# GpSimd's two-operand fp32 work on whole tiles, issued as pieces of 256 columns

## The edit

Each two-operand fp32 instruction of GpSimd on 512 or 1024 columns becomes two or four instructions of 256 columns, one behind the other; the work is the same. The semaphores that counted whole tiles now count pieces, so all waits on them are multiplied, and VectorE's own increments of them are raised to match. Two kinds of reader now wait for less than a whole tile: VectorE's sum of the residual waits for two row tiles of four, and its sum for `z` for one row tile. Where a gain pass is followed by a bias pass, all pieces of the first come ahead of those of the second. "last" (bf16 out), the masks, the roots and the two weight splits at the start stay whole.

```diff
--- before.py
+++ after.py
@@ -168,6 +168,7 @@
 }
 
 WARM_UP = 12
+LO_PIECES = 2 * KD
 PV_TILES = {"pv13": (1, 3), "pv2": (2,), "pv0": (0,)}
 BANKS = 3
 UNITS = ["n0", "n1", "n2", "n3", "n4", "n5", "n6", "n7", "n8", "n9"]
@@ -455,18 +456,18 @@
                         load_shift((r + 1) % GROUPS, (r + 1) % 2)
                     if r == 0 and live(rep, -1):
                         if rep == BATCHES:
-                            sp.wait_ge(x_lo, BATCHES)
+                            sp.wait_ge(x_lo, LO_PIECES * BATCHES)
                         elif live(rep, -2):
                             wait_released(sp, it, rep, round_of(rep, "z3"), "z3")
                         sp.dma_start(y_of(rep, -1)[:], x_rows[it - 1]).then_inc(res_loaded, 16)
                     if r == 1 and live(rep, 2):
                         if live(rep, 1):
-                            sp.wait_ge(x_lo, it + 2)
-                            sp.wait_ge(c_lo, it + 2)
+                            sp.wait_ge(x_lo, LO_PIECES * (it + 2))
+                            sp.wait_ge(c_lo, LO_PIECES * (it + 2))
                         load_inputs(it + 2)
                     if r == 1 and live(rep, -2):
                         for u in range(2):
-                            sp.wait_ge(z_ready, 2 * (it - 2) + u + 1)
+                            sp.wait_ge(z_ready, QT * (it - 2) + 2 * u + 2)
                             sp.dma_start(out_rows[it - 2][:, 2 * u:2 * u + 2, :], z[:, 2 * u:2 * u + 2, :])\
                               .then_inc(stored, 16)
                     if live(rep, off) and r == 1:
@@ -506,7 +507,10 @@
 
             def low_part(b, T, raw, high_done, done):
                 pool.wait_ge(high_done, b + 1)
-                nc.gpsimd.tensor_tensor(T[1][:], raw[:], T[0][:].bitcast(fp32), ALU.subtract).then_inc(done, 1)
+                for k in range(KD):
+                    for half in (slice(0, S // 2), slice(S // 2, S)):
+                        nc.gpsimd.tensor_tensor(T[1][:, k, half], raw[:, k, half], T[0][:, k, half].bitcast(fp32),
+                                                ALU.subtract).then_inc(done, 1)
 
             def last_part(it, rep, name):
                 j, c = qk_order(rep).index(name), int(name[1])
@@ -521,13 +525,12 @@
                                         ALU.pow).then_inc(done, 1)
 
             def finish(b, u):
-                rows = z[:, 2 * u:2 * u + 2, :]
-                pool.wait_ge(xhat2_done, 4 * b + 2 * u + 2)
-                nc.gpsimd.tensor_tensor(rows, rows, g2_row[:].unsqueeze(1).broadcast_to([P, 2, D]),
-                                        ALU.mult).then_inc(z_scaled, 1)
-                pool.wait_ge(z_scaled, 2 * b + u + 1)
-                nc.gpsimd.tensor_tensor(rows, rows, b2n_row[:].unsqueeze(1).broadcast_to([P, 2, D]),
-                                        ALU.add).then_inc(z_ready, 1)
+                for t in (2 * u, 2 * u + 1):
+                    pool.wait_ge(xhat2_done, QT * b + t + 1)
+                    nc.gpsimd.tensor_tensor(z[:, t, :], z[:, t, :], g2_row[:], ALU.mult).then_inc(z_scaled, 1)
+                for t in (2 * u, 2 * u + 1):
+                    pool.wait_ge(z_scaled, QT * b + t + 1)
+                    nc.gpsimd.tensor_tensor(z[:, t, :], z[:, t, :], b2n_row[:], ALU.add).then_inc(z_ready, 1)
 
             def step(it, rep, r, name):
                 kind, _, arg = name.partition(" ")
@@ -551,18 +554,19 @@
                     low_part(b, x_T, x_in, x_hi, x_lo)
                 elif kind == "res":
                     pool.wait_ge(res_loaded, 16 * it)
-                    rows = y_of(rep, -1)[:]
-                    nc.gpsimd.tensor_tensor(rows, rows, bo_row[:].unsqueeze(1).broadcast_to([P, QT, D]),
-                                            ALU.add).then_inc(res_ready, 1)
+                    for t in range(QT):
+                        rows = y_of(rep, -1)[:, t, :]
+                        nc.gpsimd.tensor_tensor(rows, rows, bo_row[:], ALU.add).then_inc(res_ready, 1)
                 elif kind == "y":
                     pool.wait_ge(consts_built, CONSTS + 1)
                     wait_full(pool, it, rep, round_of(rep, "yT1"), "yT1")
-                    rows = y_of(rep, -1)[:]
-                    nc.gpsimd.tensor_tensor(rows, rows, g1_row[:].unsqueeze(1).broadcast_to([P, QT, D]),
-                                            ALU.mult).then_inc(y_scaled, 1)
-                    pool.wait_ge(y_scaled, it)
-                    nc.gpsimd.tensor_tensor(rows, rows, b2_row[:].unsqueeze(1).broadcast_to([P, QT, D]),
-                                            ALU.add).then_inc(y_ready, 1)
+                    for t in range(QT):
+                        rows = y_of(rep, -1)[:, t, :]
+                        nc.gpsimd.tensor_tensor(rows, rows, g1_row[:], ALU.mult).then_inc(y_scaled, 1)
+                    for t in range(QT):
+                        rows = y_of(rep, -1)[:, t, :]
+                        pool.wait_ge(y_scaled, QT * (it - 1) + t + 1)
+                        nc.gpsimd.tensor_tensor(rows, rows, b2_row[:], ALU.add).then_inc(y_ready, 1)
 
             def iteration(it, rep):
                 if rep == 0:
@@ -585,7 +589,7 @@
                         nc.gpsimd.memset(v_aug[:, :, :, DK:DK + 1], 1.0).then_inc(v_cleared, 1)
 
             low_part(0, c_T, c_in, c_hi, c_lo)
-            pool.wait_ge(c_lo, 1)
+            pool.wait_ge(c_lo, LO_PIECES)
 
             nc.gpsimd.memset(k_stack[STACK:P].rearrange("p g h n -> p (g h n)").bitcast(fp32), PAIR_OF_ONES)\
               .then_inc(ones_built, 1)
@@ -755,10 +759,10 @@
                         rows = z[:, QT - 2:QT, :]
                         dve.wait_ge(done, QT * BATCHES)
                         nc.vector.tensor_tensor(rows, rows, g2_row[:].unsqueeze(1).broadcast_to([P, 2, D]),
-                                                ALU.mult).then_inc(z_scaled, 1)
-                        dve.wait_ge(z_scaled, 2 * BATCHES)
+                                                ALU.mult).then_inc(z_scaled, 2)
+                        dve.wait_ge(z_scaled, QT * BATCHES)
                         nc.vector.tensor_tensor(rows, rows, b2n_row[:].unsqueeze(1).broadcast_to([P, 2, D]),
-                                                ALU.add).then_inc(z_ready, 1)
+                                                ALU.add).then_inc(z_ready, 2)
 
             def read_scratch(it, rep, r, name):
                 n = 4 * it + r
@@ -815,12 +819,12 @@
                                             ALU.subtract).then_inc(free, 1)
                 elif name[0] == "a":
                     rows = y_of(rep, -1)[:, 2 * k:2 * k + 2, :]
-                    dve.wait_ge(res_ready, it)
+                    dve.wait_ge(res_ready, QT * (it - 1) + 2 * k + 2)
                     nc.vector.tensor_tensor(rows, src.rearrange("p (t n) -> p t n", t=2), rows, ALU.add)\
                       .then_inc(free, 1)
                 elif name[0] == "z":
                     b = it + batch_of(r, name)
-                    dve.wait_ge(y_ready, b + 1)
+                    dve.wait_ge(y_ready, QT * b + k + 1)
                     if k == 0:
                         after(dve, stored, 32 * b)
                     nc.vector.tensor_tensor(z[:, k, :], src[:, 0:D],
@@ -843,7 +847,7 @@
             split_weights(0)
             split_weights(1)
             dve.wait_ge(x_hi, 1)
-            nc.vector.tensor_tensor(x_T[1][:], x_in[:], x_T[0][:].bitcast(fp32), ALU.subtract).then_inc(x_lo, 1)
+            nc.vector.tensor_tensor(x_T[1][:], x_in[:], x_T[0][:].bitcast(fp32), ALU.subtract).then_inc(x_lo, LO_PIECES)
             dve.wait_ge(bias_loaded, 32)
             iterations(dve, iteration)
 
@@ -948,9 +952,9 @@
                                                maxima[:, (r + 1) % 2, :, :].rearrange("p h t -> p (h t)"), ident[:])
                 elif name[0] in "QK":
                     if name == "K0":
-                        pe.wait_ge(c_lo, it + 2)
+                        pe.wait_ge(c_lo, LO_PIECES * (it + 2))
                     if name == "Q0":
-                        pe.wait_ge(x_lo, it + 2)
+                        pe.wait_ge(x_lo, LO_PIECES * (it + 2))
                     if rep == -1:
                         pe.wait_ge(weight_lo, 1 if name[0] == "K" else 2)
                     w, T = (wq_s, x_T) if name[0] == "Q" else (wk_s, c_T)
```

## The computation

```python
q = (query @ Wq + bq).reshape(b, s, 16, 16).transpose(0, 2, 1, 3)   # k and v likewise, from ctx
scores = einsum('bhqd,bhkd->bhqk', q, k) / sqrt(16)
scores = where(j < i, scores, -1e30)                                # strictly earlier keys
attn = softmax(scores, axis=-1);  attn[:, :, 0, :] = 0
ctx = einsum('bhqk,bhkd->bhqd', attn, v).transpose(0, 2, 1, 3).reshape(b, s, d)
x = layer_norm(query + ctx @ Wo + bo, ln1_g, ln1_b)
ffn = relu(x @ W1 + b1) @ W2 + b2
out = layer_norm(x + ffn, ln2_g, ln2_b)
```

## Where the time went without the edit

| | us |
|---|---|
| median of 3 runs (lowest, highest) | 683.92 (682.42, 684.76) |
| span of the profiled execution | 682.0 |
| TensorE products busy | 606.1 (89%) |
| VectorE busy | 480.7 (70%) |
| ScalarE busy | 371.1 (54%) |
| GpSimd busy | 297.6 (44%), 295 instructions |

### Profiler output for the unedited kernel

One profiled execution on the slowest core, in us unless ns is written; L12 is line 12 of the kernel. 1 busy time (PEld: TensorE's weight loads), 2 busy tenths in 40 slices (PEclk: granted clock), 3 DMA queues, 4 the chain that ended last, 5 costly groups with the idle time before them and its releaser, 6 DMA issues.

```text
span 682.0 us, 13092 instructions
## 1 busy us (share of the span) xinstructions
PE 606.1 (89%) x4396; PEld 409.4 (60%) x4396; DVE 480.7 (70%) x1031; ACT 371.1 (54%) x647; POOL 297.6 (44%) x295
## 2 busy tenths in 40 slices
PE   5089889999999899989999899989999898897495
PEld 3026446656765577557775576556765574566475
DVE  3186767976788769975797768976797767655545
ACT  4305656675477635674477635675377534672150
POOL 5712426432472437542471437443472326245402
PEclk9658989999999999998999999999999998999679
DMA  8552543531345221630335220730324221000000
GB/s 256 152 95 47 132 72 78 117 60 29 52 128 86 48 43 38 159 64 13 61 121 81 46 46 32 163 60 12 76 58 69 48 48 62 33 1 16 16 1 32
DMA packets 38991, 46.92 MB, mean 69 GB/s; under 512 B 11168, under 2 KB 22304, under 8 KB 38944
## 3 DMA queue, kind: packets, MB, share of 16 engines
q1 hardware_dynamic: 38944, 46.31, 32.2%
HBM read 16.65 MB, written 4.19 MB: 31 GB/s over the span
## 4 chain that ended last, share of the span: by engine, by line
PE 66%; DVE 14%; SPq 10%; issue 4%; ACT 3%; POOL 1%; DMA 1%; DVEq 0%; POOLq 0%; ACTq 0%
PE scratch L861 35%; PE o_ps L928 9%; PE scores_T L911 8%; PE scores L883 7%; SPq L415 7%; DVE hid_lo L772 4%; PE scratch L935 3%; PE scores L893 3%; DVE maxima L719 2%; DVE x_T_lo L772 1%; DVE stat L736 1%; DVE y L819 1%; ACT x_T_hi L658 1%; SPq L442 1%; SPq L439 1%
## 5 line engine op out<-in xcount | busy, mean ns | idle before, releaser
L619 ACT ACTIVATE probs<-scores_T 128x512 f32<-128x512 f32 x320 | 185.8, 596 | 150.1 <-PE scores_T L911 149.2
L883 PE MATMUL scores<-qk_stack 96*128 96x384 bf16 (+3 forms) x512 | 127.2, 314 | 41.1 <-DMA qk_stack<-qk_part 18.3
L504 POOL TENSOR_SCALAR_AFFINE_SELECT probs<-probs 128x512 f32<-128x512 f32 x128 | 83.4, 662 | 165.3 <-ACT probs L619 164.9
L911 PE MATMUL scores_T<-qk_stack 98*128 98x384 bf16 (+3 forms) x512 | 123.7, 305 | 3.9 <-DMA qk_stack<-shift 3.0
L713 DVE TENSOR_REDUCE maxima<-scores 128x1 f32<-128x512 f32 x128 | 84.9, 681 | 30.7 <-PE scores L893 30.0
L520 POOL TENSOR_TENSOR rstd<-ve,minus_half 128x1 f32<-128x1 f32 (+1 forms) x48 | 29.7, 620 | 154.2 <-DVE ve L745 129.0
L772 DVE TENSOR_TENSOR hid_lo<-whole,hid_hi 128x512 fp32r<-128x512 f32 x64 | 68.7, 1082 | 38.0 <-ACT hid_hi L658 38.0
L883 PEld LDWEIGHTS scores<-qk_stack 96*128 96x128 bf16 x512 | 43.6, 99 | 78.6 <-DVE maxima L719 22.9
L928 PE MATMUL o_ps<-probs,v_aug 128*32 128x512 f32 (+3 forms) x1024 | 90.3, 449 | 0.1
L893 PE MATMUL scores<-mask,ident_b 128*128 128x256 bf16 (+1 forms) x320 | 83.7, 262 | 0.0
L911 PEld LDWEIGHTS scores_T<-qk_stack 98*128 98x128 bf16 x512 | 41.2, 98 | 68.2 <-issue 32.4
(11 more groups left out here) (126 smaller groups left out, 1185.7 us busy)
## 6 DMA issues: line engine op xcount, KB each, us to landing
qk_stack<-qk_part SPq DMA_DIRECT2D x384, 64.0 KB, 2.4
c_in<-in_ctx_T_dram SPq DMA_DIRECT2D x8, 512.0 KB, 4.9
x_in<-in_x_T_dram SPq DMA_DIRECT2D x8, 512.0 KB, 3.9
out_dram<-z SPq DMA_DIRECT2D x16, 256.0 KB, 3.0
y<-in_x_dram SPq DMA_DIRECT2D x7, 512.0 KB, 3.6
probs<-in_L_xattn_W_dram SPq DMA_DIRECT2D x1, 1024.0 KB, 8.6
v_aug<-in_L_xattn_W_dram SPq DMA_DIRECT2D x1, 1024.0 KB, 10.9
qk_stack<-shift SPq DMA_DIRECT2D x64, 4.0 KB, 1.7
```

Of the source, the lines that this page charges most:

```text
L504: nc.gpsimd.affine_select(out=part, in_=part, compare_op=ALU.is_gt, fill=0.0, base=0, pattern=[[0, GH], [1, P]], channel_multiplier=-1).th ...
L619: nc.scalar.activation(dst, bank, ACT.Exp, scale=SCALE).then_inc(exp_done, 1)
L883: nc.tensor.matmul(bank[:, at:at + w], q_stack[0:STACK, g, h, P * qt:P * qt + P], k_stack[0:STACK, g, h, 0:w], start=(at == 0), stop=False)
L911: last = nc.tensor.matmul(bank[:, at:at + S - P * kt], k_stack[0:SHIFTED, r, h, P * kt:P * kt + P], q_stack[0:SHIFTED, r, h, P * kt:S], st ...
```

## Timing with the edit

Change in run time: -3.6%.

The change took 659.35 us (657.71 to 661.11) against 683.17 us in the same session; the ratio is 0.9636, with a 95% interval of 0.9612 to 0.9661. That is 24 us less.

What follows compares the result with a forecast made beforehand. The prediction took TensorE as nearly always busy in the loop, so its idle time counted as kernel time. Loop 13 + tail 2 - price 1 = 14 us faster gave 669.5 us, between 660 and 680 us.

Steps and rivals of the forecast that it cites:

- pieces leave openings: GpSimd passes of `y`: with 256-column pieces a VectorE instruction waits for one piece, about 0.72 us, then gets in.
- back-to-back pieces without any: Rival: VectorE waits out both `y` passes, 5.8 instead of 5.1 us; about 690 us; slower given 0.10.
- 13 us for the loop: TensorE's wait behind the late-read maxima: six iterations give back about 2.2 us each of the 2.48 us stall.
- 2 us for the tail: The same overlap delays x_T_lo in the tail; TensorE waits up to 3.2 us, of which 2 us is taken.
- 1 us of price: Pieces cost GpSimd 0.5 us per whole tile, some 3 us per batch; at 44% busy, 1 us charged in all.
- the pair: VectorE's two hid_lo subtractions beside the `y` passes: about 2.6 us forecast instead of 5.06 us.

## Review

### Why it was right about the cause and short on the size

**The cause.** The kernel took 659.35 us instead of 683.17 us because VectorE no longer waits out whole GpSimd instructions. A VectorE subtraction of two SBUF tiles (hid_lo, 0.68 us alone) did not run while GpSimd multiplied or added whole tiles; two of them took 5.06 us beside the two passes of the first norm's gain and bias over 1024 columns, the maxima of the scores were read late, and TensorE stood still for 2.48 us in each of six iterations. With only these passes in pieces of 256 columns the kernel took 663.11 us (ratio to the kernel before 0.9692, 0.9634 to 0.9750); with everything in pieces but these passes it took 680.52 us and the stall stayed. With both passes replaced by fills of 1.80 us, which write SBUF and read no tile, two subtractions beside a fill took 1.28 us. By the Trainium skill, SBUF — State Buffer, section Who interferes with whom, a VectorE instruction with two SBUF inputs contends with a GpSimd instruction that reads SBUF, and not with one that only writes it. The traces agree, with 5.06 us beside the passes and 1.28 us beside a fill.

**Right: the wait ends at the next boundary, and VectorE gets in there.** The prediction held that pieces leave openings and that back-to-back pieces without any are the main risk. The gain pieces have no wait between them, and VectorE still got in: the two subtractions took 1.82 us, and 2.88 us with pieces of 512 columns. Had the two engines merely slowed each other, the length of a piece would not matter. Nor did the finer counts help by releasing readers earlier: with all pieces but whole-tile waits the kernel took 658.85 us.

**Where the sum failed.** It was 13 us for the loop, 2 us for the tail (all that comes behind the sixth stall, some 130 us) and 1 us of price, 14 us in all. By the two profiles, 682.0 and 657.0 us, the loop gave 17.6 us and the tail 7.9 us. The step that failed most is the tail, where one wait of three was counted; and a slower clock of TensorE behind its stalls had no term at all.

**Short: the loop, 13 us forecast, 17.6 us by the two profiles.** The prediction put the pair at 2.6 us and gave back 2.2 of the stall's 2.48 us. The arithmetic needed the slack instead: 5.06 us of work made a stall of 2.48 us, so a pair of 2.58 us or less makes none, and 2.6 us was already there. The whole stall went; the stretch of an iteration that holds it, between two attention products, fell from 22.76 to 20.09 us, 2.67 us each, 16.0 us in six iterations. The other 1.6 us go with the clock: in one iteration of the profile before, the granted clock was 0.72 in the 6 us after the stall (a mix of the 2.4 and the 1.2 GHz level), and that stretch took 24.37 us. TensorE had stood still for 2.48 us ahead of it. With all but these passes in pieces the same drop came in five of six iterations, and an iteration took 76.9 us instead of 75.5 us. Which of the stalls the clock punishes was not settled: five of six identical ones before passed without a drop. The size of this term varies with the execution: 13 of the kernel before took from 680.6 us, at a mean granted clock of 0.952, to 688.4 us, at 0.941.

**Short: the tail, 2 us forecast, 7.9 us measured.** The prediction counted only TensorE's wait for the low part of the last batch's normed rows (x_T_lo), and took 2 us of it. Two subtractions that took 5.15 us together before took 0.76 and 1.24 us after, and TensorE's long run of products behind them became shorter too. Before (start us, us, of the chain that ended last):

```profile
632.38 5.47 PE scratch L861 x24
641.87 1.10 PE scratch L935 x4
644.47 5.16 DVE x_T_lo L772 x2
649.67 22.35 PE scratch L861 x117
```

and after the change:

```profile
611.89 4.54 PE scratch L865 x24
620.55 1.10 PE scratch L939 x4
624.49 1.25 DVE x_T_lo L776
625.79 21.11 PE scratch L865 x117
```

From the four products to the end of the 117, 3.8 us were won: 2.6 us ahead of the 117, and 1.2 us in them, since their first 6.3 us before ran at a granted clock of 0.55, and their first 5.2 us after at 0.71. Other GpSimd steps held VectorE too, and the prediction did not look at them: the normalisation of `z` (one SBUF tile, two scalars per row) waited behind the residual sum. The kernel before, GpSimd, VectorE and TensorE in the tail, start us, us, instruction:

```profile
569.32 2.34 POOL L555 TENSOR_TENSOR y<-y,bo_row 128x1024 f32<-128x1024 f32 x1
...
569.87 1.94 DVE L750 TENSOR_SCALAR z<-z,mv,rstd 128x256 f32<-128x256 f32 x1
...
572.46 0.39 PE L883 MATMUL scores<-qk_stack 96*128 96x512 bf16 x1 [1.71 <-DVE maxima L719]
```

and after the change:

```profile
552.23 3.06 POOL L559 TENSOR_TENSOR y<-y,bo_row 128x256 f32<-128x256 f32 x4
...
552.78 0.40 DVE L754 TENSOR_SCALAR z<-z,mv,rstd 128x256 f32<-128x256 f32 x1
...
553.85 0.39 PE L887 MATMUL scores<-qk_stack 96*128 96x512 bf16 x1 [0.18 <-DVE maxima L723]
```

The normalisation took 0.40 us instead of 1.94 us, TensorE's wait fell by 1.53 us, and the stretch became 2.7 us shorter; the rest goes again with the clock, 0.63 before in the 4.1 us behind this stall, 1.00 after the change. The same hold came once more, behind the last residual sum, before and after:

```profile
628.62 2.42 DVE L750 TENSOR_SCALAR z<-z,mv,rstd 128x256 f32<-128x256 f32 x1 [0.66 <-POOL rstd L520]
...
609.74 0.80 DVE L754 TENSOR_SCALAR z<-z,mv,rstd 128x256 f32<-128x256 f32 x1 [0.66 <-POOL rstd L524]
```

It was worth 1.6 us, and the 24 products behind it, at a granted clock of 0.50 before and 0.64 after, took 4.54 us instead of 5.47 us, 0.9 us less. In sum 3.8 + 2.7 + 1.6 + 0.9 = 9.0 us were won in the tail; the mask named below cost 0.9 us of them, and some 0.2 us are spread over the rest. The parts that go with the clock, 1.2, about 1.1 and 0.9 us, are an estimate from these rows; no run held the clock and took the waits away.

**The price, 1 us forecast, about 0.9 us seen.** In the tail a mask behind the longer passes came 0.9 us late for the attention products. The first 147 us were 0.7 us longer by the two profiles, but that part lies between 144.28 and 148.03 us in seven profiles, so the 0.7 us can't be put on the change; what is visible there is a low part that GpSimd makes in 2.78 instead of 2.37 us and for which TensorE waits. The 28 us more of GpSimd time show no other cost in the two profiles. In sum 17.6 + 0.2 + 7.9 - 0.7 = 25.0 us, where the prediction had 13 + 2 - 1 = 14 us; 659.35 us lies just below its range of 660 to 680 us.

### What to carry to other kernels

Where VectorE rows of one shape have a mean well above their minimum (hid_lo 1.08 against 0.68 us, `z` 1.09 against 0.40 us), look for a GpSimd instruction that reads SBUF at the same time and ends just before they do; that wait is counted as busy time. Cutting the long GpSimd instruction lets VectorE in at each boundary for some 20% more GpSimd time; it pays where VectorE is on the path of the bottleneck, and only until the delay fits the slack (2.58 us here). List every such overlap, in the tail too, and count with a stall of TensorE the slower clock that can follow it (1.6 us behind one stall of 2.48 us here).

### What was not expected of the hardware

- A GpSimd fill, 1.80 us long, did not delay the two-tile subtractions of VectorE at all (1.28 us for two), while whole passes of 2.38 and 2.69 us over two tiles held one each to their ends (5.06 us for two).
- VectorE's normalisation with one SBUF tile waited for GpSimd as well (1.94 us beside a whole residual sum, 0.40 us beside one in pieces).
- In one profile before, one stall of 2.48 us out of six was followed by a lower granted clock; with all but the `y` passes in pieces it was five out of six.
